# Expert numbers of the second layer's sorted tiles: loaded into registers for four quads at a time

## The chip, the cores and the metric

The kernel runs on one core of a Trainium2 chip. The metric is the device time of one execution in microseconds (us), as the median of several runs. The profile is one further execution, recorded by the hardware profiler; its times are given from the start of its span.

## The reference

Four blocks follow one another on x of shape (4 batches, 1024 tokens, 128 features): a gated scan over the tokens, a mixture of 8 experts with one expert for each token, attention, and a mixture of 16 experts with four experts for each token. The change lies in the last block:

```python
logits = hidden_states @ router_w + router_b
probs = softmax(logits)
topw, topi = top_k(probs, 4)            # 4 of 16 experts for each token
topw = topw / sum(topw)
...
hmid = gelu(x @ w1e + b1e)              # 128 -> 256
acc + (hmid @ w2e + b2e) * ce[:, None]  # 256 -> 128, weighted sum over experts
```

`x` here is the layer norm of the attention's result, and the sum is added to it.

## The kernel before

The second expert layer is computed on sorted copies of the tokens, batch by batch. VectorE counts, for each expert, the tokens that chose it, and gives every (token, choice) pair a row in a sorted list in which each expert's rows fill whole tiles of 128 (`token_top`, `token_positions`). GpSimd scatters the token rows there by indirect transfers (`dispatch`, L593). A batch has 48 tiles, each with one expert. The tiles' expert numbers are worked out by VectorE (`tile_experts`) and stand as integers in `tex1`, one row of 192 words, 48 for each batch.

TensorE works on **quads** of four tiles: Q1 = 48 quads, 12 for each batch, numbered 0 to 47. A quad has two pairs of tiles. For each pair `hidden1` makes the 256 hidden features of two tiles: for each of 4 blocks of 128 features three matmuls of `product` (L1357, L1358, L1359, since weights and rows are split in a high and a low half) and one for the bias (L1513). `output1` makes the result of a pair of the quad before: L1528, L1529, L1530 twice for each tile and L1531 for the bias. The order on TensorE, in `quad1`, is: hidden of pair 0 of quad q; the load of the expert numbers of quad q + 1; output of pair 0 of quad q - 1; hidden of pair 1; output of pair 1 of quad q - 1. 

Which weights a matmul reads depends on the expert number, which the TensorE sequencer holds in a register. `experts_of1(tile, n)` loads n words of `tex1` into n registers by one instruction of TensorE's sequencer (TENSOR_LOAD in the profile, L1493). The addresses are made from them by register instructions in the same sequencer, ahead of the matmuls that need them: FUSED_REGOPS (several operations in one, at L1357, L1528, L1529) and ALU_OP (one operation, at L1359). For L1357 a group makes (expert times 2), times 128, times 2 bytes, plus the tensor's address: four operations. TensorE waits for `r_tex` once, in quad 23, ahead of the load for quad 24, since the numbers of the last two batches are made while quads run.

Beside TensorE in a quad: ScalarE takes the gelu of each pair twice (L726 in float32, L728 in float16), VectorE subtracts them for the low half (L1309), copies the quad's result out of PSUM (L1315), and, in quads 22 to 29, 32 to 39 and 40 to 47, adds up the gathered results of an earlier batch (`combine`, L1322). SyncE asks for the transposed rows of a quad (`rows_in`, L484, four buffers, after the copy of the quad four before) and stores results (`rows_out`, L490). GpSimd gathers a batch's results token by token once its 12 quads are stored (`collect`, L604, 32 indirect transfers for each batch). In quads 1 to 9 the engines also do the routing of the last batch.

Of the kernel before, what the change touches and what calls it, by code (L numbers as in the profile page):

```python
# [28 lines left out]
def build(nc, L0_attn_x, L0_attn_W, L0_ffn_Wr, L0_ffn_br, L0_ffn_ln_g, L0_ffn_ln_b, L0_ffn_W1, L0_ffn_b1,  # L29
# [4 lines left out]
    TB = 4  # L34
# [21 lines left out]
    SB = QB * TB  # L56
    Q1 = B * QB
    XS1 = 4
    COMBINE_AT = (22, 32, 40)


# [6 lines left out]
    with ExitStack() as ctx:  # L68
# [3 lines left out]
        def sem(name):  # L72
            return ctx.enter_context(nc.semaphore(name))
# [268 lines left out]
        gath1 = [[sem(f"gath1_{b}_{t}") for t in range(TB)] for b in range(2)]  # L342
        in_xs1 = [sem(f"in_xs1_{k}") for k in range(XS1)]
        y_st1 = [sem("y_st1_0"), sem("y_st1_1")]
# [55 lines left out]
        def after(engine, semaphore, count):  # L400

            if not (isinstance(count, int) and count <= 0):
                engine.wait_ge(semaphore, count)
# [8 lines left out]
        def _(sp):  # L412
# [60 lines left out]
            def rows_in(q):  # L473
# [4 lines left out]
                if q == 0:  # L478
                    sp.wait_ge(p_lo_odd, B * JT)
                    sp.wait_ge(p_lo_even, B * JT)  # L480
                if q >= XS1:
                    sp.wait_ge(h1_mm, 2 * (q - XS1 + 1))
                for a in range(2):
                    sp.dma_start_transpose(xg1[q % XS1][:, a, :], xs1_dram[b][k * N:(k + 1) * N, a * D:(a + 1) * D]).then_inc(in_xs1[q % XS1], 16)  # L484

# [7 lines left out]
            def result(b, h):  # L493

                sp.wait_ge(yadd1, JT * b + TB * (h + 1))
                sp.dma_start(out_per[b][:, h * N:(h + 1) * N],
                             x[:, JT * b + TB * h:JT * b + TB * (h + 1), :].rearrange("p j d -> p (j d)")).then_inc(y_out, 16)

            for q in range(Q1 + 3):
# [4 lines left out]
                for b in range(B - 1):  # L504
                    if q - 3 == COMBINE_AT[b] + JT:
                        result(b, 0)
                        result(b, 1)
            for b in range(B):
                for h in range(2):
                    if b == B - 1 or COMBINE_AT[b] + JT + 3 >= Q1 + 3:  # L510
                        result(b, h)
# [366 lines left out]
        def _(dve):  # L878
# [432 lines left out]
            def output1(q, par):  # L1311

                dve.wait_ge(y1_mm, q + 1)
                after(dve, y_st1[par], 16 * (q // 2))
                nc.vector.tensor_copy(ysb[:, par, :], ps[:, 6 + par, :]).then_inc(y1_cp, 1)  # L1315

            def combine(b, t):

                dve.wait_ge(gath1[b % 2][t // 2], 16 * 2 * K1 * (b // 2 + 1))
                xt = x[:, b * JT + t, :]  # L1320
                for k in range(K1):
                    ins = STT(out=xt, in0=yg1[b % 2][:, t, k, :], scalar=gate1[:, b, t * K1 + k:t * K1 + k + 1], in1=xt,  # L1322
                              op0=ALU.mult, op1=ALU.add)
                    if k < K1 - 1:
                        link(ins)
                ins.then_inc(yadd1, 1)

            for q in range(Q1):
# [14 lines left out]
                for b in range(B - 1):  # L1343
                    if 0 <= q - COMBINE_AT[b] < JT:
                        combine(b, q - COMBINE_AT[b])
            output1(Q1 - 1, 1)
# [5 lines left out]
        def _(pe):  # L1352
# [70 lines left out]
            def experts_of(tile, n):  # L1423

                return nc.values_load_multi_w_load_instructions(
                    tex[0:1, ds(tile, n)], (mybir.EngineType.PE,), min_val=0, max_val=E0 - 1,
                    skip_runtime_bounds_check_because="the sort's last step takes the minimum with E0 - 1 of a count")[1]
# [30 lines left out]
            def quad(q, par, before, experts):  # L1458

                coming = None  # L1460
                for t in range(TB):
                    if t == 1 and q + 1 < QUADS:
                        turned(q + 1, 1 - par)
                        coming = experts_of((q + 1) * TB, TB)
                    hidden(q, t, par, experts[t])
                    if t >= LAG:
                        output(q, t - LAG, par, experts[t - LAG])
                    elif q > 0:
                        output(q - 1, t + TB - LAG, 1 - par, before[t + TB - LAG])
                return experts, coming  # L1470
# [5 lines left out]
            before, experts = None, experts_of(0, TB)  # L1476
            for q in range(QUADS):
                before, experts = quad(q, q % 2, before, experts)
# [12 lines left out]
            def experts_of1(tile, n):  # L1491

                return nc.values_load_multi_w_load_instructions(  # L1493
                    tex1[0:1, ds(tile, n)], (mybir.EngineType.PE,), min_val=0, max_val=E1 - 1,
                    skip_runtime_bounds_check_because="the sort's last step takes the minimum with E1 - 1 of a count")[1]
# [5 lines left out]
            def hidden1(q, pr, par, pair):  # L1501
                buf = 2 * par + pr
                if pr == 0:
                    pe.wait_ge(in_xs1[q % XS1], 32 * (q // XS1 + 1))
                after(pe, gelu1, q * 2 + pr - 3)
                for i in range(2):
                    t = 2 * pr + i
                    xi = (xg1[q % XS1][:, 0, t * P:(t + 1) * P], xg1[q % XS1][:, 1, t * P:(t + 1) * P])
                    for c in range(NI1):
                        w = ds((pair[i] * NI1 + c) * P, P)  # L1510
                        o = ps[:, 2 + buf, (i * NI1 + c) * P:(i * NI1 + c + 1) * P]
                        product(o, (w1_hi[:, w], w1_lo[:, w]), xi, last=False)
                        ins = mm(o, c1_rows[:, c * P:(c + 1) * P], one_expert(q * TB + t), start=False, stop=True)  # L1513
                ins.then_inc(h1_mm, 1)

            def output1(q, pr, par, pair):
                buf = 2 * par + pr
                pe.wait_ge(lo1, q * 2 + pr + 1)
                if pr == 0:
                    after(pe, y1_cp, q - 1)  # L1520
                for i in range(2):
                    t = 2 * pr + i
                    o = ps[:, 6 + par, t * P:(t + 1) * P]
                    for c in range(NI1):
                        w = ds(pair[i] * NI1 + c, 1)
                        both = w2_parts[:, w].rearrange("p a h n -> p (a h n)")
                        cols = slice((i * NI1 + c) * P, (i * NI1 + c + 1) * P)
                        mm(o, h_hi[:, buf, cols], both[:, 0:P], start=c == 0, stop=False)  # L1528
                        mm(o, h_hi[:, buf, cols], both[:, P:2 * P], start=False, stop=False)  # L1529
                        mm(o, h_lo[:, buf, cols], both[:, 0:P], start=False, stop=False)  # L1530
                    ins = mm(o, one_expert(q * TB + t), c2_rows[:], start=False, stop=True)  # L1531
                if pr == 1:
                    ins.then_inc(y1_mm, 1)

            def quad1(q, par, before, experts):

                coming = None
                for pr in range(2):
                    hidden1(q, pr, par, experts[2 * pr:2 * pr + 2])
                    if pr == 0 and q + 1 < Q1:  # L1540
                        if q + 1 == 2 * QB:
                            pe.wait_ge(r_tex, 2 * B)
                        coming = experts_of1((q + 1) * TB, TB)
                    if q > 0:
                        output1(q - 1, pr, 1 - par, before[2 * pr:2 * pr + 2])
                return experts, coming

            def token_turn(b, half, bank):

                pe.wait_ge(r_normed, 2 * b + half + 1)  # L1550
                turn([xh8[:, half * TB + t, :] for t in range(TB)], bank, r_tr)

            def token_logits(b, bank):

                pe.wait_ge(r_t32, 2 * b + 2)
                for t in range(JT):
                    ins = mm(ps[:, bank, t * E1:(t + 1) * E1], xT32[:, t // TB, (t % TB) * P:(t % TB + 1) * P], Wr[1][:],
                             start=True, stop=True)
                ins.then_inc(r_logit, 1)
# [128 lines left out]
            pe.wait_ge(x3_done, B)  # L1688
            pe.wait_ge(r_lgread, B - 1)
            pe.wait_ge(r_cntread, B - 1)  # L1690
            before, experts = None, experts_of1(0, TB)
            for q in range(Q1):
                before, experts = quad1(q, q % 2, before, experts)
                if q in (3, 4):
                    if q == 4:
                        pe.wait_ge(r_t32, 2 * B - 1)
                    token_turn(B - 1, q - 3, 1)
                if q == 5:
                    token_logits(B - 1, 1)
                if q == 7:  # L1700
                    pe.wait_ge(r_lgread, B)
                    token_ranks(B - 1, 1)
# [28 lines left out]
```

## Time and profile before

| | |
|---|---|
| runs | 767.3, 767.34, 768.06 us; median 767.34 |
| profiled execution | 766.5 us, of which the span is 764.6 us |
| mean granted TensorE clock | 0.85 |
| TensorE matmul busy | 530.9 us (69% of the span), 5864 matmuls |
| VectorE busy | 508.4 us (66%) |
| ScalarE busy | 367.9 us (48%) |
| GpSimd busy | 364.3 us (48%) |
| DMA | 86.58 MB, mean 113 GB/s |

Busy time is the time in which an engine has at least one instruction in work. In the rows below PE is TensorE with its matmuls and PEld its weight loads; a q behind an engine's name (PEldq) marks instructions of its sequencer, which are not counted as busy. DVE is VectorE, ACT ScalarE, POOL GpSimd and SPq the queue of SyncE. L1493 is line 1493 of the kernel. Names behind an instruction are what it writes, "<-", and what it reads. In a timeline row the first number is the start in us and the second the length; in brackets stands the idle time of the engine before it and what the profile takes to have ended it. The granted clock is a share of the full speed of 2.4 GHz. The ends of matmuls are modelled, their starts recorded.

### The profile page before, as it was taken

The page shows a single profiled execution, that of the slowest core. Times are in us where ns is not written, and L with a number is a line of the kernel's source. Part 1 is how long each engine was busy: PE and PEld are TensorE (multiplying, and loading weights), DVE is VectorE, ACT ScalarE, POOL GpSimd, SP SyncE. Part 2 cuts the span into 40 slices and gives each one's busy share as a digit, 9 for nine tenths or more (in the row PEclk, how much of TensorE's full clock was granted, in tenths as well). Part 3 has the DMA queues.
Part 4 walks back from the last instruction along what each step waited for, and adds up shares of the span by engine and source line. Part 5 has one row for each costly group of instructions (what it writes and reads, how often), then busy time and mean ns, then how long its engine had stood idle before and what let it go on. Part 6 is the DMA issues. An engine that isn't in the chain of part 4 may idle for free.

```text
span 764.6 us, 17175 instructions
## 1 busy us (share of the span) xinstructions
PE 530.9 (69%) x5864; PEld 409.1 (54%) x5864; DVE 508.4 (66%) x1288; ACT 367.9 (48%) x666; POOL 364.3 (48%) x371
## 2 busy tenths in 40 slices
PE   2363731899992338898969773999999999999300
PEld 1231630799881014755537373777777777777200
DVE  4589984467667897869897947577444665666322
ACT  3573640366638148276765752855444444444100
POOL 4000047400706903122067677775777777276374
PEclk9785555899995579999989976999999999999755
DMA  8992004723321060000011151475778979587221
GB/s 241 406 420 114 1 29 138 235 57 85 108 61 55 14 219 1 2 1 2 1 39 50 38 105 49 98 167 132 161 158 157 152 169 193 130 181 154 90 65 51
DMA packets 122911, 86.58 MB, mean 113 GB/s; under 512 B 60400, under 2 KB 110272, under 8 KB 122832
## 3 DMA queue, kind: packets, MB, share of 16 engines
q1 hardware_dynamic: 112592, 64.49, 31.0%
q0 software_dynamic: 10240, 20.99, 11.3%
q8 instruction: 55, 0.90, 0.5%
q14 instruction: 24, 0.20, 0.1%
HBM read 26.72 MB, written 46.14 MB: 95 GB/s over the span
## 4 chain that ended last, share of the span: by engine, by line
PE 38%; DVE 26%; issue 12%; POOL 10%; ACT 9%; DMA 5%; POOLq 0%; SPq 0%; ACTq 0%; DVEq 0%
PE ps L1357 4%; POOL stage_b L604 4%; DVE h_parts L1266 4%; PE ps L1359 4%; DMA xs_t<-xs_scratch 4%; PE ps L1358 3%; PE ps L1529 3%; DVE ysb L1315 3%; PE ps L1366 3%; ACT h_parts L728 3%; PE ps L1528 3%; PE ps L1452 2%; PE ps L1623 2%; DVE x L1123 2%; POOL xs_scratch L558 2%
## 5 line engine op out<-in xcount | busy, mean ns | idle before, releaser
L1309 DVE TENSOR_TENSOR h_parts<-h,h_parts 128x512 f16<-128x512 f32 x96 | 65.9, 690 | 92.4 <-ACT h_parts L728 69.0
L726 ACT ACTIVATE h<-ps 128x512 f32<-128x512 f32 x96 | 57.3, 597 | 121.5 <-PE ps L1513 112.2
L1528 PE MATMUL ps<-w_parts,h_parts 128*128 x384 | 85.1, 225 | 16.8 <-DVE ysb L1315 12.5
L1357 PE MATMUL ps<-wB,w_hi 128*128 128x128 f16 x384 | 87.5, 228 | 7.7 <-DVE rank L1233 4.6
L1529 PE MATMUL ps<-w_parts,h_parts 128*128 x384 | 87.2, 227 | 0.3
L1358 PE MATMUL ps<-wB,w_hi 128*128 128x128 f16 x384 | 86.0, 224 | 0.0
L1359 PE MATMUL ps<-wB,w_lo 128*128 128x128 f16 x384 | 86.0, 224 | 0.0
L1513 PE MATMUL ps<-sel,c_rows 128*128 128x128 f16 x384 | 85.0, 221 | 0.0
L1530 PE MATMUL ps<-w_parts,h_parts 128*128 x384 | 84.0, 219 | 0.0
L604 POOL DMA_INDIRECT stage_a<-ys_scratch,pos x64 | 63.0, 985 | 31.6 <-issue 31.6
L604 POOL DMA_INDIRECT stage_b<-ys_scratch,pos x64 | 61.3, 957 | 33.2 <-issue 33.2
L565 POOL DMA_INDIRECT h_parts<-ys_scratch,pos x32 | 30.8, 962 | 75.8 <-DMA ys_scratch<-ysb 66.7
L558 POOL DMA_INDIRECT xs_scratch<-h,pos x16 | 17.0, 1064 | 98.9 <-DVE pos L1040 94.3
L728 ACT ACTIVATE h_parts<-ps 128x512 f16<-128x512 f32 x96 | 56.9, 593 | 0.0
L1100 DVE SCALAR_TENSOR_TENSOR s_lo<-ps,s_hi 128x512 f16<-128x512 f32 x48 | 33.0, 690 | 33.0 <-ACT s_hi L699 32.3
L593 POOL DMA_INDIRECT xs_scratch<-s_hi,pos x32 | 34.2, 1069 | 43.4 <-DVE pos L1238 34.0
L1623 PE MATMUL ps<-v_hi,stage_b 128*128 128x130 f16 x256 | 48.7, 230 | 7.5 <-DVE h_parts L1266 7.5
L1528 PEld LDWEIGHTS ps<-w_parts,h_parts 128*128 128x128 f16 x384 | 36.9, 96 | 29.7 <-issue 25.2
L699 ACT ACTIVATE s_hi<-ps 128x512 f16<-128x512 f32 x48 | 28.6, 596 | 44.4 <-PE ps L1439 44.1
L1624 PE MATMUL ps<-v_lo,stage_b 128*128 128x130 f16 x256 | 48.7, 228 | 0.0
L1625 PE MATMUL ps<-v_hi,h_parts 128*128 128x130 f16 x256 | 48.6, 228 | 0.0
L1322 DVE SCALAR_TENSOR_TENSOR x<-stage_b,gate,x 128x128 f32<-128x128 f32 x64 | 22.2, 353 | 37.5 <-DMA stage_b<-ys_scratch,pos 35.8
(287 smaller groups left out, 1975.2 us busy)
## 6 DMA issues: line engine op xcount, KB each, us to landing
xs_scratch<-ysb SPq DMA_DIRECT2D x30, 512.0 KB, 10.5
ys_scratch<-ysb SPq DMA_DIRECT2D x60, 256.0 KB, 2.4
xs_t<-xs_scratch SPq DMA_DIRECT2D x12, 256.0 KB, 3.1
x<-in_L_attn_x_dram SPq DMA_DIRECT2D x4, 512.0 KB, 6.1
stage_a<-in_L_ffn_W_dram SPq DMA_DIRECT2D x1, 2048.0 KB, 8.5
stage_b<-in_L_ffn_W_dram SPq DMA_DIRECT2D x1, 2048.0 KB, 14.8
stage_a<-in_L_ffn_w_dram SPq DMA_DIRECT2D x1, 2048.0 KB, 10.5
stage_b<-in_L_ffn_w_dram SPq DMA_DIRECT2D x1, 2048.0 KB, 16.5
```

Of the source, the lines that this page charges most:

```text
L604: nc.gpsimd.indirect_dma_start(yg1[b % 2][:, t, k, :], None, ys1_dram[b], bass.IndirectOffsetOnAxis(pos1[:, b, t * K1 + k:t * K1 + k + 1], ...
L726: nc.scalar.activation(h32[:, buf, :], ps[:, 2 + buf, :], ACT.Gelu, scale=1.0 / WS)
L728: nc.scalar.activation(h_hi[:, buf, :], ps[:, 2 + buf, :], ACT.Gelu, scale=1.0 / WS).then_inc(gelu1, 1)
L1309: TT(h_lo[:, buf, :], h32[:, buf, :], h_hi[:, buf, :], ALU.subtract).then_inc(lo1, 1)
L1357: mm(out, a[0], b[0], start=True, stop=False)
L1358: mm(out, a[0], b[1], start=False, stop=False)
L1359: return mm(out, a[1], b[0], start=False, stop=last)
L1513: ins = mm(o, c1_rows[:, c * P:(c + 1) * P], one_expert(q * TB + t), start=False, stop=True)
L1528: mm(o, h_hi[:, buf, cols], both[:, 0:P], start=c == 0, stop=False)
L1529: mm(o, h_hi[:, buf, cols], both[:, P:2 * P], start=False, stop=False)
L1530: mm(o, h_lo[:, buf, cols], both[:, 0:P], start=False, stop=False)
L1623: mm(o, ph, v_hi[:, kt, :], start=kt == 0, stop=False)
```

## The change

A constant AT_ONCE = 4 is added. Ahead of quad 0 the kernel loads the expert numbers of quad 0 (4 words), as before, and then those of quads 1 to 3 (12 words) in a second instruction. Within `quad1` the numbers of the next quad are taken from a list `more` of numbers already in registers. Only when that list is empty, which is so in quads 3, 7, 11 and so on to 43, is a load made, of 16 words for the next four quads. It stands where the load stood. The wait for `r_tex` in quad 23 stays where it is, ahead of the load for quads 24 to 27. Nothing else is different.

```diff
+    AT_ONCE = 4
...
-            def quad1(q, par, before, experts):
+            def quad1(q, par, before, experts, more):
 
                 coming = None
                 for pr in range(2):
...
                     if pr == 0 and q + 1 < Q1:
                         if q + 1 == 2 * QB:
                             pe.wait_ge(r_tex, 2 * B)
-                        coming = experts_of1((q + 1) * TB, TB)
+                        if not more:
+                            more = experts_of1((q + 1) * TB, AT_ONCE * TB)
+                        coming, more = more[:TB], more[TB:]
                     if q > 0:
                         output1(q - 1, pr, 1 - par, before[2 * pr:2 * pr + 2])
-                return experts, coming
+                return experts, coming, more
...
-            before, experts = None, experts_of1(0, TB)
+            before, experts, more = None, experts_of1(0, TB), experts_of1(TB, (AT_ONCE - 1) * TB)
             for q in range(Q1):
-                before, experts = quad1(q, q % 2, before, experts)
+                before, experts, more = quad1(q, q % 2, before, experts, more)
```

## Rows read from the trace of the kernel before

**Rows 1.** Windows: length, busy PE PEld DVE ACT POOL, clock, DMA share, GB/s
```profile
475.20:521.60 46.40, 41.77 (x553) 35.99 (x553) 28.57 (x77) 29.62 (x53) 34.01 (x33) 0.94 0.56 123
521.60:706.65 185.05, 171.15 (x2283) 138.49 (x2281) 108.19 (x219) 82.49 (x153) 126.69 (x128) 1.00 0.78 161
```
**Rows 2.** Chain that ended last, its end: start us, us, what
```profile
712.51 2.40 DMA ys_scratch<-ysb
...
717.73 0.94 POOL stage_b L604
...
756.77 2.43 DMA stage_b<-ys_scratch,pos
```
**Rows 3.** Waits of TensorE between 521.60 and 706.65 us
```profile
PE ps L1528 <- DVE ysb L1315: 12.1, 34, 0.5
PE ps L1528 <- issue: 1.5, 4, 0.4
```
**Rows 4.** Line L1493, whole span and then the same window
```profile
L1493 PEldq TENSOR_LOAD <-tex x48: 328/332/365, 475.3 to 702.7; - x48
...
L1493 PEldq TENSOR_LOAD <-tex x38: 328/332/365, 522.5 to 702.7; - x38
```
**Rows 5.** Timeline of TensorE, end of pair 0's hidden matmuls in quads 46 and 47
```profile
702.70 0.22 PE L1513 MATMUL ps<-sel,c_rows 128*128 128x128 f16 x1
703.26 0.23 PE L1528 MATMUL ps<-w_parts,h_parts 128*128 x1 [0.34 <-DVE ysb L1315]
...
707.59 0.22 PE L1513 MATMUL ps<-sel,c_rows 128*128 128x128 f16 x1
707.76 0.23 PE L1528 MATMUL ps<-w_parts,h_parts 128*128 x1
```
**Rows 6.** Timeline of VectorE around quads 46 and 47
```profile
704.55 0.69 DVE L1309 TENSOR_TENSOR h_parts<-h,h_parts 128x512 f16<-128x512 f32 x1
...
707.39 0.68 DVE L1315 COPY ysb<-ps 128x512 f32<-128x512 f32 x1
707.99 1.50 DVE L1322 SCALAR_TENSOR_TENSOR x<-stage_a,gate,x 128x128 f32<-128x128 f32 x4
```
**Rows 7.** TensorE in quads 0, 7 and 8 (timeline), and a wait before 521.6
```profile
475.77 0.29 PE L1357 MATMUL ps<-wB,w_hi 128*128 128x128 f16 x1 [4.61 <-DVE rank L1233]
...
476.81 0.31 PE L1359 MATMUL ps<-wB,w_lo 128*128 128x128 f16 x1
476.92 0.31 PE L1513 MATMUL ps<-sel,c_rows 128*128 128x128 f16 x1
...
511.60 0.22 PE L1513 MATMUL ps<-sel,c_rows 128*128 128x128 f16 x1
512.21 0.23 PE L1528 MATMUL ps<-w_parts,h_parts 128*128 x1 [0.39 <-DVE ysb L1315]
...
517.71 0.22 PE L1513 MATMUL ps<-sel,c_rows 128*128 128x128 f16 x1
518.20 0.23 PE L1528 MATMUL ps<-w_parts,h_parts 128*128 x1 [0.28 <-issue]
...
PE ps L1528 <- DVE h_parts L1309: 2.3, 3, 1.3
```
**Rows 8.** Lines of the sequencer's other instructions: min/median/max ns
```profile
L1359 PEldq ALU_OP  x312: 32/32/32, 521.6 to 709.7; - x156
L1357 PEldq FUSED_REGOPS  x312: 55/58/60, 521.5 to 709.5; - x156
L403 PEldq EVENT_SEMAPHORE  x163: 51/51/2751, 20.4 to 710.8; - x163
```
**Rows 9.** Timelines of SyncE (first row) and GpSimd
```profile
698.80 2.51 SPq L484 DMA_TRANSPOSE wA<-xs_scratch  x2
...
662.73 0.94 POOL L604 DMA_INDIRECT stage_a<-ys_scratch,pos  x1 [12.38 <-issue]
...
702.76 0.94 POOL L604 DMA_INDIRECT stage_a<-ys_scratch,pos  x1 [0.30 <-issue]
```

## The prediction

> **What bounds the kernel now.** I read the page first, then the chain of waits, then the timeline of one quad. The page and the windows [rows 1] say that the edited stretch, the 48 quads of the second expert layer, begins at 475.2 us of a span of 764.6, and its steady part lasts from 521.6 to 706.65. There TensorE is busy 171.15 of 185.05 us at a granted clock of 1.00. VectorE has 108.19 and ScalarE 82.49 us, GpSimd 126.69, and the DMA engines a share of 0.78. That window is quads 9 to 46, 38 of them at 4.87 us. So TensorE sets the pace of the quads. The time after its end cannot shrink by this change, it only moves: the chain [rows 2] leads from the last store at 712.51 over 32 gathers to 759.2 us. A microsecond off TensorE's stretch is one off the end.
>
> Within the stretch TensorE still idles once per quad. Its waits there [rows 3] are 34 + 4 = 38 in all, every one before L1528, 13.6 us together. That is as many as there are quads, and as many as there are loads of expert numbers (L1493) in the same window [rows 4], each 328 to 365 ns, median 332. The list puts 34 of the waits down to the copy L1315. The timeline [rows 5] speaks against that name: in quad 46, where a load stands between the last L1513 and the first L1528, the matmuls start 703.26 - 702.70 = 0.56 us apart. In quad 47, which has no load after it to make, the same two stand 707.76 - 707.59 = 0.17 us apart, although the copy L1315 then runs from 707.39 for 0.68 us, past the matmul's start [rows 6]. So the copy is not waited for, and the load is. Both places hold the same semaphore waits and the same address arithmetic, so the difference of **0.39 us is what one load costs**: its 0.33 and 0.06 of step to the next instruction of the sequencer.
>
> **The change, part by part.** Before, 48 loads of 4 words: one ahead of quad 0 and one in each of quads 0 to 46. After, 13: one of 4 and one of 12 ahead of quad 0, and one of 16 in quads 3, 7, ... 43. All instructions besides stay in place and order.
>
> *Removed in the steady stretch.* Quads 9 to 46 hold 38 loads [rows 4], of which those of quads 11, 15, ... 43, nine, stay. 29 x 0.39 = 11.3 us. Summed as idle time the same 29 would be 29 x 13.6/38 = 10.4 us; I take the starts, since the ends of matmuls are modelled.
>
> *Removed before that.* The load of quad 0 costs nothing: no two matmuls of its half are further apart than 0.11 us, the step at the lower clock [rows 7]. In quads 1 to 6 what is saved runs into waits for VectorE, which is busy with the last batch's routing: TensorE's waits for L1309 there are 2.3 us [rows 7]. I count 0. In quad 8 the gap is 518.20 - 517.71 = 0.49 against 0.17 [rows 7]: 0.3 us.
>
> *The one added ahead of quad 0.* It is exposed, since the first matmul (475.77, after an idle time of 4.61) stands behind it [rows 7]: 0.39 us plus eight more words.
>
> *The larger loads.* Call D what 16 words cost over 4. Nine stay in the steady stretch and one in quad 7, which is likewise exposed (512.21 - 511.60 = 0.61 [rows 7]); quad 3's lies in the wait for L1309. The added load of 12 has two thirds of D. Sum: 11.3 + 0.3 - 0.4 - (9 + 1 + 0.67) x D = **11.2 - 10.7 D**.
>
> No row shows a load of more than 4 words, so D is bounded. Below: nothing per word, D = 0, or what a further register operation costs the sequencer, as a single operation takes 32 ns and the group at L1357, four of them, 55 to 60 [rows 8]: 9 ns, D = 0.11. Above: the load is all words, 332/4 = 83 ns each, D = 1.0. With a base as large as a plain semaphore wait (51 ns [rows 8]) it is (332 - 51)/4 = 70 ns, D = 0.84. I see no reason for a gain from more words. Of these I take 25 ns, D = 0.3. It is nearer to the register operation, because a word of one instruction ends as a register write like it; it stands above that, because the word has also to be fetched, and the fetch is what makes this instruction six times as long as an arithmetic group. 11.2 - 3.2 = 8.0 us.
>
> Here the Trainium skill, page "Runtime: NRT & Kernel Launch", section on the mechanics of instruction fetch, speaks against the change: register loads from HBM are put at some 200 ns per register, even in bulk. Taken over, 16 words would be 3.2 us and D near 2.4, and the sum about -14 us. The trace does not agree on the size, with four words out of SBUF in 0.33 us [rows 4]; what is left of the rule is its shape, a price that goes with the number of registers.
>
> **What becomes late next.** The kept gap of 0.17 us holds two satisfied waits. One is for the subtraction L1309: for the outputs at 707.76 it began at 704.55 and took 0.69 [rows 6], 2.5 us of slack against 0.39 taken away. The transposed rows of quad 47 are issued from 698.80 for 2.51 us [rows 9] and used at 706.65, where the window of rows 1 ends. That is a lead of 7.9 us over about two quads, and it shrinks by at most 0.8. GpSimd is free at 662.73 - 12.38 = 650.4, and waits those 12.38 us for quad 35's rows [rows 9]. By then the quads have won about 8 us at most, so it is still TensorE that sets its third batch. The last of that batch's 32 gathers begins at 702.76 [rows 9]. With the 2.43 us that the very last one of the kernel takes to land [rows 2] it is there at 705.2, and it is read at 707.99 [rows 6]: 2.8 us of slack. Against it stand eight removed loads less two times D between quads 37 and 46, 3.1 - 0.6 = 2.5 us. Just enough, no term. The last 40 us of gathers move unchanged.
>
> The profiled execution took 766.5 us, 1.9 beyond its span; the median of the runs is 767.34, and it is there that I subtract: 767.3 - 8.0 = **759.3 us**.
>
> **Rivals.**
> *A, the forecast*: fetching words is mostly a fixed price, D from 0 to 0.6, a gain of 4.8 to 11.2 us.
> *B, the price goes by the word* (70 to 83 ns): for it speaks that one instruction of 0.33 us is much for a fixed step. Against it stands the 9 ns of a register operation. The gain is 2.2 to 0.5 us, 765.1 to 766.8; with 60 ns (D = 0.72) it is 3.5.
> *C, the transfers bind*: the rows for a quad are requested only after the copy of four quads earlier, a loop two quads long. If they land just in time, the pace is theirs and nothing is won, 767.3; if only some are late, half, 763. For it is a DMA share of 0.78. Against it, TensorE waits for nothing before L1357 in 185 us [rows 3].
> *D, slower*: the 16 words are fetched as four loads of 4 behind one another, each with its full 0.39. Then D = 3 x 0.39 = 1.17 to 1.23 with another step, the sum is 11.2 - 13.1 = -1.9 us, 769.3. It decides from D = 1.05 on. For it is only that no longer load is seen; against it, that 4 words already go in one instruction [rows 4].
> *E, the loads are hidden anyway*, the 0.17 of quad 47 having another cause: only the added load counts, 767.7. In quad 0 it is so [rows 7]. Against it stand 38 gaps for 38 loads.
>
> E is also what the Trainium skill would lead to, page "Advanced Engine Details and Errata", on the sequencer loop: while the sequencer's own code executes, further engine instructions can be read and queued. The trace agrees in quad 0 alone; in the steady stretch it has 0.56 against 0.17 us.
>
> **How the numbers follow.** A 0.67, B 0.18, C 0.07, D 0.05, E 0.03. Runs of this kernel spread over 0.8 us, so about 0.2% or 1.5 us can be told from no change. Faster by more: A, B below D = 0.91 (0.13) and half of C: 0.84. Slower: most of D, 0.04. Within: 0.12. The range begins at D = 0, 767.3 - 11.2 = 756.1, rounded to 756.0. It ends at 765.4, just beyond 70 ns per word (765.1), and leaves out the rest of B, most of C, and D and E.
>
> **What would show it.** L1493 should appear 13 times, with 12 of them longer than 332 ns; their length less 332 is D, which I expect at 0.3 and the load of 16 at 0.6 us. The gap from L1513 to L1528 should be 0.17 us in three quads of four, and 0.56 + D in the fourth. Four quads should last 4 x 4.87 - 3 x 0.39 + 0.3 = 18.6 us. The waits before L1528 should fall from 38 to about 9. The last gathers should begin near 717.7 - 8.0 = 709.7 us. Wrong would be: a load of 16 of over 1.1 us (B or D), waits before L1357 for transposes (C), or gaps of 0.5 us without a load (E).

## The result, and the profile after

The changed kernel is faster, by less than half of what was forecast. The median of 21 runs is 764.65 us against 768.38 us for the kernel before in the same sessions; the ratio is 0.9952, 95% interval [0.9937, 0.9966], so 3.7 us less, between 2.6 and 4.8. The forecast was 8.0 us. The measured gain lies below that of rival A (4.8 to 11.2) and just above the 3.5 us that the prediction gave for 60 ns a word; in its price it is rival B, about 65 ns for each further word in loads of 4 to 32 words. Whether the chip pays by the word or by portions of four words is taken up under "The price".

The profiled execution of the changed kernel took 771.64 us, the longest of its 21 runs, with a span of 769.8. Its part before the first load of expert numbers is 9.1 us longer than before (484.4 against 475.3 [rows 4]), and nothing of the change lies there, so all readings below start at that load. The line numbers are one to three higher than before (L1494 is the load, L1514 and L1529 are the matmuls on either side of it). The end of the chain of waits, and on GpSimd the first of the last batch's gathers:

```profile
717.99 3.50 DMA ys_scratch<-ysb
...
761.91 2.47 DMA stage_b<-ys_scratch,pos
```

```profile
723.10 0.95 POOL L605 DMA_INDIRECT stage_b<-ys_scratch,pos  x1 [11.96 <-issue]
```

The chain ends as before [rows 2], with a store and then the gathers. From the first load to where the last gather is under way it is 761.91 - 484.4 = 277.5 us, in the kernel before 756.77 - 475.3 = 281.5 [rows 2, 4]: 4.0 us less, which agrees with the runs.

The loads, first over the whole span and then in quads 9 to 46 (min/median/max in ns):

```profile
L1494 PEldq TENSOR_LOAD <-tex x13: 331/1109/1225, 484.4 to 694.0; - x13
...
L1494 PEldq TENSOR_LOAD <-tex x9: 1102/1109/1225, 541.5 to 694.0; - x9
```

There are 13, and 9 in the steady stretch, as the diff says. The shortest, 331 ns, is the one of 4 words. The one of 12 words took 843 ns, and the 16 words take 1109. Against 332 ns for 4 words [rows 4] that is D = 1.109 - 0.332 = **0.78 us, where 0.3 was taken**.

Windows, with the columns of rows 1: quads 0 to 8 with the load before them, and quads 9 to 46:

```profile
484.30:531.20 46.90, 40.28 (x552) 35.36 (x552) 28.69 (x77) 29.56 (x53) 33.63 (x33) 0.95 0.53 122
531.20:712.10 180.90, 169.62 (x2283) 138.70 (x2280) 108.25 (x219) 82.54 (x153) 129.37 (x128) 1.00 0.80 165
```

The steady stretch is 180.9 us instead of 185.05 [rows 1], for the same 2283 matmuls at the same granted clock of 1.00. VectorE, ScalarE and GpSimd are busy for the same time to within 3 us. The first window is half a microsecond longer than its counterpart (46.90 against 46.40). It holds the longer start ahead of quad 0, 0.9 us, and what quads 0 to 8 won, 0.4 us; both are taken apart below.

Waits of TensorE in the second window (total us, times, longest):

```profile
PE ps L1529 <- DVE ysb L1316: 6.8, 6, 1.2
PE ps L1529 <- issue: 3.6, 3, 1.2
PE ps L1529 <- DVE h_parts L1310: 0.3, 1, 0.3
PE ps L1358 <- DMA wA<-xs_scratch: 0.2, 1, 0.2
```

Of 38 waits before this matmul [rows 3] ten are left: nine at the nine loads (6 + 3, up to 1.2 us each instead of 0.4 or 0.5) and one of 0.3. The idle time only fell from 13.6 to 10.7 us, since each of the waits that stay is some three times as long (10.4 / 9 = 1.16 us against 0.36). The last row is one late transpose, 0.2 us in 181.

Starts on TensorE: ahead of quad 0; the end of pair 0 in quad 43, where a load of 16 words stands; the same place in quad 44, where none stands (start us, us):

```profile
485.80 0.28 PE L1358 MATMUL ps<-wB,w_hi 128*128 128x128 f16 x1 [5.51 <-issue]
...
694.00 0.22 PE L1514 MATMUL ps<-sel,c_rows 128*128 128x128 f16 x1
695.33 0.23 PE L1529 MATMUL ps<-w_parts,h_parts 128*128 x1 [1.12 <-DVE ysb L1316]
...
699.67 0.22 PE L1514 MATMUL ps<-sel,c_rows 128*128 128x128 f16 x1
699.84 0.23 PE L1529 MATMUL ps<-w_parts,h_parts 128*128 x1
```

The gap is 0.17 us without a load, as read in quad 47 of before [rows 5], and 695.33 - 694.00 = 1.33 us with one, which is 0.17 + 1.11 + 0.05. The nine gaps of this kind in the steady stretch run from 1.33 to 1.46 us. So nothing of the long load is hidden there. Ahead of quad 0 TensorE idles 5.51 us instead of 4.61 [rows 7].

Where the time went, from the starts of quad 0, quad 9 and quad 47 (475.77, 521.59, 706.65 before; 485.80, 531.25, 712.11 after):

| part | predicted gain, us | by the formula with D = 0.775 | measured in the profiles |
|---|---|---|---|
| ahead of quad 0 | -0.6 | -0.9 | 4.61 - 5.51 = -0.9 |
| quads 0 to 8 | 0.0 | 0.3 - 0.8 = -0.5 | 45.82 - 45.45 = +0.4 |
| quads 9 to 46 | 8.6 | 11.3 - 7.0 = 4.3 | 185.06 - 180.86 = +4.2 |
| after them, to the last gather | 0.0 | 0.0 | 50.12 - 49.80 = +0.3 |
| sum | 8.0 | 2.9 | 4.0 (runs: 3.7) |

The second row parts from the formula, and the two profiles show why. After quad 7 TensorE does the ranks of the last batch's tokens, and waits for VectorE's `sel_bf` ahead of them. Before and after:

```profile
516.38 0.22 PE L1564 MATMUL ps<-sel_bf,tri_bf 128*128 128x128 bf16 x1 [0.77 <-DVE sel_bf L1222]
...
526.40 0.22 PE L1567 MATMUL ps<-sel_bf,tri_bf 128*128 128x128 bf16 x1 [0.38 <-DVE sel_bf L1223]
```

Counted from the first matmul of quad 0 it starts after 516.38 - 475.77 = 40.61 and 526.40 - 485.80 = 40.60 us. So whatever quads 0 to 7 won or lost, the longer load of quad 7 with it, this wait took up; it shrank from 0.77 to 0.38 us. All of the 0.4 us comes behind it, in quad 8, whose load is gone: 521.59 - 516.38 = 5.21 against 531.25 - 526.40 = 4.85 us.

### The profile page after: what moved, and what is told of

The parts are those of the page before. It is cut to its first block, busy times and chain, and to the rows that moved or that the text cites. A ratio compares the mean times of both kernels' runs of the same rounds, so it can differ in the third digit from the quotient of the medians.

```text
span 769.8 us, 17129 instructions
## 1 busy us (share of the span) xinstructions
PE 532.6 (69%) x5853; PEld 415.2 (54%) x5864; DVE 508.4 (66%) x1288; ACT 368.2 (48%) x666; POOL 364.8 (47%) x371
## 4 chain that ended last, share of the span: by engine, by line
PE 45%; DVE 24%; POOL 9%; issue 8%; ACT 7%; DMA 6%; SPq 0%; POOLq 0%; ACTq 0%; DVEq 0%
PE ps L1358 6%; PE ps L1360 5%; PE ps L1359 4%; PE ps L1530 4%; DMA xs_t<-xs_scratch 4%; POOL stage_b L605 4%; DVE h_parts L1267 3%; PE ps L1529 3%; PE ps L1367 3%; PE ps L1453 2%; PE ps L1626 2%; PE ps L1514 2%; DVE x L1124 2%; PE ps L1627 2%; POOL xs_scratch L559 2%
## 5 line engine op out<-in xcount | busy, mean ns | idle before, releaser
L1529 PE MATMUL ps<-w_parts,h_parts 128*128 x384 | 85.3, 225 | 15.5 <-DVE ysb L1316 8.1
L1358 PE MATMUL ps<-wB,w_hi 128*128 128x128 f16 x384 | 88.8, 231 | 8.6 <-issue 5.5
L1359 PE MATMUL ps<-wB,w_hi 128*128 128x128 f16 x384 | 87.4, 228 | 0.0
L1514 PE MATMUL ps<-sel,c_rows 128*128 128x128 f16 x384 | 84.8, 221 | 0.0
L1529 PEld LDWEIGHTS ps<-w_parts,h_parts 128*128 128x128 f16 x384 | 36.9, 96 | 26.4 <-issue 18.3
L1358 PEld LDWEIGHTS ps<-wB,w_hi 128*128 x384 | 39.0, 101 | 16.1 <-issue 9.7
```

The source lines that it names most:

```text
L1358: mm(out, a[0], b[0], start=True, stop=False)
L1359: mm(out, a[0], b[1], start=False, stop=False)
```

## The experiments

Each was timed against the kernel before on the same chip; ratios are to that kernel. The theory after the result: a load costs TensorE a small fixed time and some 65 ns for each word, all of it exposed. Its rivals: a long load costs more for another reason (each quad's place, the wait beside it, contention), or it goes by portions of several words, or something besides the loads holds the quads back.

**The same words in other portions.** The first splits each load of 16 into four of 4 (and the 12 into three), the second loads for two quads at a time, 8 words.

```diff
-                            more = experts_of1((q + 1) * TB, AT_ONCE * TB)
+                            more = sum((tuple(experts_of1((q + 1 + n) * TB, TB)) for n in range(AT_ONCE)), ())
```

> The changed kernel with each load of 16 words issued as four loads of 4 at the same place, and the load of 12 as three. Theory W: a load of 4 is 0.332 us and its step 0.057, so a kept gap is 0.17 + 4 x 0.39 = 1.73 us, D is 1.17, and the sum 11.2 - 10.7 x 1.17 = -1.3 us, ratio 1.002 to before, 4 us slower than the change as it was made. If what the one long load saves is not the fixed part of an instruction, it is as fast as the change, ratio 0.995.

```diff
-    AT_ONCE = 4
+    AT_ONCE = 2
```

> The changed kernel with AT_ONCE = 2: loads of 8 words in quads 1, 3, ... 45. Theory W, price 0.074 us and 64.5 ns a word: a load of 8 takes 0.59 us, a gap with it 0.82, D is 0.26, and the gain is 19 x 0.39 - 19 x 0.26 - 0.26 (quad 7) + 0.3 (quad 8) - 0.4 (start) = 2.1 us, ratio 0.997. If up to 8 words were one fetch and only longer loads paid by the word, the load takes 0.33 us, and the gain is 7.3 us, ratio 0.9905.

The split gave 1.0025 [1.0002, 1.0048], 1.9 us slower than before, with an interval of 0.2 to 3.7. Its gap in quad 27 is 614.30 - 612.57 = 1.73 us:

```profile
612.57 0.22 PE L1514 MATMUL ps<-sel,c_rows 128*128 128x128 f16 x1
614.30 0.23 PE L1529 MATMUL ps<-w_parts,h_parts 128*128 x1 [1.52 <-issue]
```

That is 0.17 + 4 x 0.39, so loads behind one another add up in full. It is among the shortest of the nine such gaps, which run from 1.72 to 2.12 us; in some of them the last of the four loads took up to 651 ns, and no run shows why. TensorE also waits twice, 1.6 us together, for transposed rows in this profile's quads 9 to 46. Set beside this gap, the load of 16 words in one instruction is better by 0.4 us. Two quads at a time gave 0.9988 [0.9969, 1.0008], with loads of

```profile
L1494 PEldq TENSOR_LOAD <-tex x25: 328/592/699, 477.4 to 697.6; - x25
```

592 ns and a gap of 0.82 us. The length came as expected. The gain of 2.1 us that was expected lies just inside the interval (2.4 us faster to 0.6 slower); this profile's quads 9 to 46 took 182.4 us, 2.6 less than before.

**The number of words alone.** The kernel before, with a load in every quad in its old place, which asks for 16 words (12, 8 and 4 in quads 44, 45 and 46); the quad uses the first four. The number of loads and all else are as before.

```diff
-                        coming = experts_of1((q + 1) * TB, TB)
+                        coming = experts_of1((q + 1) * TB, min(4, Q1 - 1 - q) * TB)[:TB]
```

> The kernel before, one load a quad in its old place, but each load asks for 16 words of which the quad uses the first 4 (fewer ones at the very end). Number and place of the loads are unchanged, only the words per load differ. If a load costs 74 ns and 64.5 ns a word (the theory now), each of the 38 loads of the steady stretch takes 1.11 us instead of 0.33 and the gap behind it grows from 0.56 to 1.33 us: 38 x 0.774 = 29.4 us, with quads 7 and 8 about 31 us, ratio 1.040. With the 25 ns a word that the prediction took: 12 us, 1.016. If words that nobody uses are not fetched: 1.000 and loads of 332 ns.

Measured 1.0418 [1.0386, 1.0449], 32 us slower. The loads (whole span), the gap in one quad, and TensorE's waits in quads 9 to 46:

```profile
L1493 PEldq TENSOR_LOAD <-tex x48: 331/1106/1377, 477.2 to 737.6; - x48
```

```profile
698.91 0.22 PE L1513 MATMUL ps<-sel,c_rows 128*128 128x128 f16 x1
700.34 0.23 PE L1528 MATMUL ps<-w_parts,h_parts 128*128 x1 [1.21 <-DVE ysb L1315]
```

```profile
PE ps L1528 <- DVE ysb L1315: 40.5, 37, 1.3
PE ps L1528 <- issue: 1.2, 1, 1.2
```

The same 38 waits are there as in rows 3, now 1.1 us each instead of 0.36. The list again puts 37 of them down to the copy, which was not touched, and whose waits have grown threefold with the words of the load. The gap shown is one of the longer; the usual one is 1.34 us. Quads 9 to 46 took 212.8 us, 27.7 more than before, where 35 x 0.774 + 0.52 + 0.26 = 27.9 follow from the lengths of the loads. This is the cleanest evidence that the number of words sets the price, as nothing but the word count was changed. The 25 ns of the prediction would have given 1.016.

**One load more in each quad.** A second load of the same four numbers, first unused and then used by the outputs:

```diff
+                        experts_of1((q + 1) * TB, TB)
                         coming = experts_of1((q + 1) * TB, TB)
```

> The kernel before with every load inside a quad made twice. Theory W (exposed in full): the gap grows from 0.56 to 0.95 us in steady quads, 40 x 0.39 = 15.6 us are added, ratio 1.020. If the sequencer's loads were hidden behind queued matmuls (E), nothing changes; if the quads had slack towards a transfer, the addition would be smaller than 10 us.

```diff
-                        coming = experts_of1((q + 1) * TB, TB)
+                        coming = experts_of1((q + 1) * TB, TB) + experts_of1((q + 1) * TB, TB)
...
-                        output1(q - 1, pr, 1 - par, before[2 * pr:2 * pr + 2])
+                        output1(q - 1, pr, 1 - par, before[TB + 2 * pr:TB + 2 * pr + 2])
```

> The kernel before with two loads of the same 4 words in each quad, both used (one for the hidden matmuls, one for the output matmuls of a quad), so that neither can be dropped. Theory W (a load is exposed in full, instruction by instruction): the gap L1513 to L1528 of steady quads goes from 0.56 to 0.95 us, 38 x 0.39 = 14.8 us and 0.4 to 1.2 before, ratio 1.020 to 1.021. Theory E (loads hide behind queued matmuls, or a transfer sets the pace): under 5 us, ratio under 1.007.

The first gave 0.9994 [0.9972, 1.0016] and told nothing: its trace holds 48 loads, so the one whose numbers nobody uses had been dropped when the program was compiled. The second has 96 loads and gave 1.0267 [1.0236, 1.0299]:

```profile
611.25 0.22 PE L1513 MATMUL ps<-sel,c_rows 128*128 128x128 f16 x1
612.21 0.23 PE L1528 MATMUL ps<-w_parts,h_parts 128*128 x1 [0.73 <-DVE ysb L1315]
```

The gap is 0.96 us, 0.40 more than in rows 5, for one load of 4 words more. It confirms the 0.39 on which the prediction's 11.3 us rest. Quads 9 to 46 are 201.7 - 185.1 = 16.6 us longer, 0.44 us each, a little over the gap's 0.40. The address arithmetic has other lengths there too (55 ns at L1528 instead of 46), so the 0.44 is not the load's alone. The start of quad 9 comes 47.48 us after that of quad 0 instead of 45.82, and the whole kernel is longer by some 20 us where 15 to 16 were expected. Up to quad 9 the second load is thus exposed in part; some 2 us of the 20 are not placed.

**No load at all in the quads.** The numbers of quad 0 are used for all quads; the choice of weights after quad 0 is left out.

```diff
-                        coming = experts_of1((q + 1) * TB, TB)
+                        coming = experts
```

> No load inside a quad: all quads use the four expert numbers loaded ahead of quad 0 (left out: the choice of the right expert's weights after quad 0; the work and its amount stay). Theory W (a load's price goes by the word, 64 ns each over 74, all of it exposed): the gap L1513 to L1528 of pair 0 is 0.17 us in every steady quad, a quad lasts 4.87 - 0.39 = 4.48 us, and against before 38 x 0.39 + 0.39 (quad 7) + 0.3 (quad 8) = 15.5 us go, ratio 0.980. Rival C (rows or gathers arrive too late once TensorE is faster): waits before L1357 or before L1309 through L1322 take part of it back, and the gain is clearly under 12 us, ratio over 0.985.

Measured 0.9902 [0.987, 0.9935], half of the gain expected, although the experiment took away more than it meant to: with equal numbers in all quads the address arithmetic, 32 register instructions a quad, was made only once and vanished too. A quad that waits for nothing takes 3.36 us there instead of 4.87. Of this 1.51 us only 0.39 is the load. What holds the kernel then is in the waits between 520 and 700 us:

```profile
DVE x L1322 <- DMA stage_a<-ys_scratch,pos: 25.1, 6, 8.0
...
PE ps L1528 <- DVE h_parts L1309: 19.2, 9, 6.4
PE ps L1357 <- DMA wB<-xs_scratch: 14.0, 9, 4.6
...
PE ps L1357 <- DMA wA<-xs_scratch: 6.0, 5, 1.6
```

VectorE waits up to 8.0 us for gathered results, TensorE up to 6.4 us for VectorE, and TensorE waits 14 times for transposed rows. This is rival C, one step further on: with quads of 3.4 us the transfers bind, and the kernel gains about 7.5 us and no more. At 4.76 us a quad, as after the change, it is one wait of 0.2 us. How much of the forecast's 8 us C would have let through was not tried.

**Fewer words for the same numbers.** VectorE packs the four numbers of a quad in one word, and TensorE's sequencer takes them apart by a shift and a mask; loads are of 4 words for four quads. In a second version they are of 12 words, one for each batch, three of the four placed at waits. VectorE's packing and the new address formulas are not shown here.

```diff
+                return tuple((word >> (4 * n)) & 3840 for n in range(TB))
...
-                            more = experts_of1((q + 1) * TB, AT_ONCE * TB)
-                        coming, more = more[:TB], more[TB:]
+                            more = experts_of1(q + 1, AT_ONCE)
+                        coming, more = taken(more[0]), more[1:]
```

> The changed kernel with the four expert numbers of a quad packed into one word by VectorE (three more small instructions a batch), so that a load for four quads has 4 words; the sequencer takes them apart with shifts and ands, 7 more single register operations a quad (912 in all where there were 576). Loads stand where the change has them. Theory W: the loads take 0.332 us, D = 0, 11.2 us are gained by the sum of the prediction; of the register operations the run without loads showed 44 in a quad to be worth 4.48 - 3.36 = 1.12 us, 25 ns each, so 7 x 0.025 x 39 = 7 us are lost: net 4 us, ratio 0.9945. If each single operation costs its 32 ns and a step of 50, 21 us are lost, ratio 1.013.

```diff
+                        if q in (3, 6, 23):
+                            more = more + experts_of1((1, 2, 3)[(3, 6, 23).index(q)] * QB, QB)
+                        coming, more = taken(more[0]), more[1:]
```

> The packed words, 12 at a time for a whole batch: batch 0 ahead of the last waits before quad 0, batch 1 in quad 3 and batch 2 in quad 6 (at waits for VectorE), batch 3 in quad 23. Theory W with 25 ns for a register operation: 38 x 0.39 + 0.4 + 0.3 + 0.4 - 0.9 (quad 23) - 0.9 (quad 6) - 7.0 = 7.1 us, ratio 0.991, if rows and gathers keep up. With 82 ns for an operation it is 7 us slower, 1.009.

They gave 1.0195 [1.0164, 1.0226] and 1.0163 [1.0135, 1.0191], both slower than the kernel before and beyond the worse of the two values expected. The loads are short as intended (332 and 862 ns, medians), but each quad without a load takes 5.0 to 5.1 us instead of 4.4 to 4.5. The packed kernel has 7 single register operations more in a quad. Two of them stand between the pairs, where the matmuls of the changed kernel start 696.54 - 696.48 = 0.06 us apart:

```profile
629.62 0.22 PE L1542 MATMUL ps<-c_rows,sel 128*128 128x128 f16 x1
629.81 0.23 PE L1365 MATMUL ps<-wB,w_hi 128*128 128x128 f16 x1
```

Here it is 0.19. In all 0.56 us for 7 operations, 80 ns each, though their rows show 36 ns; this is a net figure, as the fused groups are shorter in the packed kernel (42 to 46 ns instead of 46 to 60). The expectation had 25 ns, from 44 register instructions in a quad; the trace of before holds 32, which makes 35 ns, and even that was too low. Taking a number apart (0.56 / 4 = 0.14 us) costs more than the 65 ns of loading it.

**Loads put where TensorE waits anyway.** Three versions of the changed kernel. In the first the numbers of quads 0 to 3 are loaded in one instruction ahead of the last waits before quad 0. In the second these are the 32 words of quads 0 to 7, those of quads 8 to 11 come in quad 5, and the rest as in the changed kernel. The third also loads those of quads 12 to 15 right after quad 7, ahead of the wait for the router's logits.

```diff
+            first = experts_of1(0, AT_ONCE * TB)
+            before, experts, more = None, first[:TB], first[TB:]
             pe.wait_ge(x3_done, B)
             pe.wait_ge(r_lgread, B - 1)
             pe.wait_ge(r_cntread, B - 1)
-            before, experts, more = None, experts_of1(0, TB), experts_of1(TB, (AT_ONCE - 1) * TB)
```

> The changed kernel, with the expert numbers of quads 0 to 3 loaded in one instruction of 16 words ahead of the last waits before quad 0, so that this load lies in a wait. All later loads as in the changed kernel. By the theory now the two loads of 4 and 12 words ahead of quad 0 (0.33 + 0.84 us and their steps, 1.3 us) leave the path: the changed kernel's 0.9952 becomes 0.9935 (0.9945 by the formula's sum of 2.9 + 1.3 = 4.2 us). If the time ahead of quad 0 was hidden by another engine, it stays at 0.9952.

```diff
+            first = experts_of1(0, 8 * TB)
...
-                        if not more:
-                            more = experts_of1((q + 1) * TB, AT_ONCE * TB)
+                        if q == 5 or (q >= 11 and not more):
+                            more = more + experts_of1((q + 1) * TB + len(more), AT_ONCE * TB)
```

> The numbers of quads 0 to 7 in one load of 32 words ahead of the last waits before quad 0 (TensorE idles 4.6 us there), those of quads 8 to 11 in quad 5, where TensorE waits for VectorE, and from quad 11 on 16 words every fourth quad as in the changed kernel. Theory W: the first load takes 0.074 + 32 x 0.0645 = 2.14 us and costs nothing, quads 7 and 8 have no load, and the gain against before is 29 x 0.39 - 9 x 0.774 + 0.7 + 0.4 = 5.4 us, ratio 0.993, some 2 us better than the change. If the time ahead of quad 0 is not what matters, it is the same as the change, 0.995.

```diff
-                        if q == 5 or (q >= 11 and not more):
+                        if q == 5 or (q >= 15 and not more):
...
                 if q == 7:
+                    more = more + experts_of1(12 * TB, AT_ONCE * TB)
                     pe.wait_ge(r_lgread, B)
```

> As the version with 32 words loaded ahead of the last waits (0.9924), and the 16 words of quads 12 to 15 are loaded right after quad 7, ahead of a wait of TensorE of 1.0 to 1.9 us for the router's logits; the loads in the quads are then those in quad 5 and in quads 15, 19, ... 43. One load of 16 words less is exposed in the steady stretch: 1.106 + 0.06 = 1.2 us, ratio 0.991. If the wait after quad 7 ends at a fixed time after quad 7's work and not at another engine's time, the load is only moved, 0.9924.

They gave 0.9921 [0.9892, 0.9949], 0.9924 [0.9896, 0.9952] and 0.9917 [0.9886, 0.9948]. All three beat the kernel before by some 6 us. The medians of the first and third, 763.4 and 762.6 us on one chip, differ by less than their spread. Against the changed kernel only the mechanism is shown, not a difference of the runs beyond their intervals. First matmul of quad 0, in the first version:

```profile
477.25 0.28 PE L1358 MATMUL ps<-wB,w_hi 128*128 128x128 f16 x1 [4.32 <-DVE rank L1234]
```

The idle time is 4.32 us instead of 5.51, so the 1.2 us of the two loads is gone. In the third version the load stands behind the first of these two matmuls, for 1.12 us:

```profile
517.22 0.22 PE L1532 MATMUL ps<-c_rows,sel 128*128 128x128 f16 x1
519.07 0.22 PE L1567 MATMUL ps<-sel_bf,tri_bf 128*128 128x128 bf16 x1 [1.62 <-DVE sel_bf L1223]
```

The two starts are 1.85 us apart; in the second version, with no load there, they were 1.90. So this load cost nothing, and quads 9 to 46 took 179.2 us, against 180.5 in the first version and 180.9 in the second, which have one load more in them. The second version gave one more length, 2183 ns for 32 words.

**The price.** Put together, with the number of words: 4: 332 ns, 8: 592, 12: 843, 16: 1106 (the usual length in the steady stretch), 32: 2183. The line through 4 and 16 words is 74 ns + 64.5 ns a word. It gives 590 and 848 for 8 and 12, and 2138 for 32, 2% under what was measured.

All of these are multiples of four words, so they fit 258 ns for each portion of four words just as well. Only the packed kernel has two other loads, ahead of quad 0: one word, then three words that start at the second.

```profile
L1501 PEldq TENSOR_LOAD <-tex x13: 312/332/862, 481.2 to 705.4; - x13
```

The shortest, 312 ns at 481.2 us, is the single word, and the longest, 862 ns at 481.6, the three; the line through 4 and 16 words would give 139 and 268. So a price for each word alone is ruled out below four: one word costs nearly what four do. Four words in one portion, and words fetched singly when they don't make up a whole portion, would give all seven lengths to within some 6%, at 258 ns for a fetch; but this rests on one load of each kind, and whether the count or the place of the three words matters was not tried.

## Why the prediction was right on the sign and wrong on the size

**What bounds, right.** Quads 9 to 46 are TensorE's, the load is what it waits for, and the list names the wrong releaser. The gap without a load (0.17 us), the cost of one load of 4 words (0.39, and 0.40 for one more) and the count (29 removed, 9 kept) all came as read. Time saved in the quads reached the end in full, and the gathers after them moved unchanged (49.8 us after the start of quad 47, 50.1 before).

**The term that failed: D, what 16 words cost over 4.** It was taken at 0.3 us, 25 ns for a word, and is 0.775, 64.5 ns. The sum 11.2 - 10.7 D gives 2.9 us for the measured D, inside the interval of 2.6 to 4.8; without the D of quad 7, which is wrong (below), it is 11.2 - 9.7 x 0.775 = 3.7. The bounds for D, 0 and 1.0, held it, and so did the range. The error was in the choice between them. The prediction took the register operation's 9 ns as the nearest row, "because a word of one instruction ends as a register write like it". But a word of a load is a read out of SBUF first, and of that only one row spoke: an instruction of 332 ns for four words. With one size of a transfer in the trace, its split in a fixed part and a part that grows is unknown. What bounds the fixed part from rows is another instruction of the same sequencer with no words to fetch. This was the semaphore wait of 51 ns, it stood in the text, and it leads to 70 ns a word, 6 ns off the measurement and not 40.

**Rival B's price came, with a chance of 0.18.** Its own ends, 70 to 83 ns, are a little high. That its 3.5 us for 60 ns is what was measured within 0.2 is luck: with 64.5 ns the same sum gives 2.9, and the D of quad 7 makes up the rest. Its mechanism, a price for each word, is shown only in steps of four; with portions of four words rival D's picture, four fetches behind one another, is as near, without the fixed part of each. The Trainium skill, page "Runtime: NRT & Kernel Launch", section on the mechanics of instruction fetch, puts register loads from HBM at some 200 ns a register, even in bulk. Out of SBUF the runs agree with growth without a discount for bulk, from 4 to 32 words, and not with the size, which is a third of that; for one word and for three they have more, 312 and 862 ns. The prediction had set the rule aside for its size and with it the growth that was right.

**The start, right in kind.** The two loads ahead of quad 0 were predicted to cost 0.4 + 0.67 D. That is 0.9 us with the D measured, and 0.9 was seen.

**Quads 0 to 8, wrong in quad 7.** The formula has 0.3 - 0.8 = 0.5 us of loss at the measured D; 0.4 us of gain was seen. The prediction read the gap beside quad 7's load (0.61 us) as exposed and charged D there. The gap did grow, but the wait for `sel_bf` behind quad 7 took it up: the matmul that ends this wait starts 40.6 us after quad 0 before and after, and also, to within 0.06 us, in the kernels with split loads and with loads for two quads. Where each quad has a load of 16 words it is pushed back, to 45.1 us, and with no load at all it comes at 39.7. What was predicted for quad 8 alone, 0.3 us, is what the stretch won (0.36). That the saved loads of quads 1 to 6 come to nothing was right.

**Rivals A, C, D and E.** A, D up to 0.6, is out. C, the transfers, did not bind: one late transpose of 0.2 us. It is the next bound, as the kernel without loads shows. Rival D decides from D = 1.05 on, and the measured D lies 0.27 us below; made on purpose, with four loads, it cost 1.9 us, as the prediction gave, but in an interval of 0.2 to 3.7 and with waits for rows in it that the prediction did not count. E is out, as the gap grows by the whole length of every load. The page "Advanced Engine Details and Errata" of the Trainium skill, on the sequencer loop, lets further engine instructions be queued while the sequencer's code runs. The trace after does not show such cover at any load of the steady stretch: 1.33 us against 0.17.

**The signs.** Of those listed: 13 loads came; a load of 16 took just over the 1.1 us that was named as pointing to B or D, and B's price it was; the gaps were 0.17 to 0.21 us in the steady quads without a load (but for one of 0.55); four quads took 19.0 us (18.6 expected, 19.5 before); the waits fell from 38 to 10; the last gathers began at 723.10, 3.7 us earlier when counted from the first load (8 expected).

## What to carry to other kernels

Merging n instructions into one saves n - 1 times the fixed part, and here only that. Before a merge is priced, look for the same instruction at a second size; if the trace has one size only, bound the fixed part by an instruction of the same queue that moves nothing, and let the rest grow with the size. A gap beside an instruction is its price only if no wait for another engine follows that would take it up. A load of register values is worth moving ahead of a wait that is there anyway (two such moves took some 1.2 us each off TensorE's path), more than it is worth making larger or packing.

## What was not expected of the hardware

- A load of TensorE's sequencer out of SBUF took 74 ns + 64.5 ns for each word, linear over 4 to 32 words (332, 592, 843, 1106, 2183 ns) in steps of four. One word took 312 ns and three took 862. In the steady stretch each load lengthened the gap between two matmuls by its whole length.
- The address arithmetic is dearer than the loads were. Without it and without the load a quad took 3.36 us instead of 4.87. With 0.39 for the load that leaves 1.12 us for 32 register instructions, 35 ns each. Seven single operations more cost 0.56 us net, 80 ns each, where their own rows show 36.
- The granted clock had no part in it: 1.00 in quads 9 to 46 before, after and with 16 words in every quad. In the kernel with no loads, where TensorE waits for transfers, it was 0.94 there.
